# First k-step in column halves, second k-step's loads in halves, seven warm-up matmuls

**Profiler page.** How to read it: one execution, slowest core, us unless ns; L and a number is a source line. 1 busy time by engine, 2 the same in 40 slices (tenths; PEclk the granted TensorE clock), 3 DMA queues, 4 the chain that set the end, 5 groups by cost and what they waited for, 6 DMA issues and landing times.

```text
span 171.1 us, 2119 instructions
## 1 busy us (share of the span) xinstructions
PE 164.5 (96%) x746; PEld 134.9 (79%) x746; DVE 97.2 (57%) x173; ACT 77.7 (45%) x163; POOL 70.6 (41%) x79
## 2 busy tenths in 40 slices
PE   7999999999999999999999999999999999999970
PEld 2688888888888888888888888888888888888960
DVE  0787475622369969111379969011389879035792
ACT  2688557823741378014741477015151573113641
POOL 1001902972950398603940498504000593003821
PEclk9999999999999999999999999999999999999997
DMA  3999887063316964390303855430003766520041
GB/s 93 315 380 430 330 249 290 0 245 123 124 48 249 214 228 163 99 326 30 123 0 71 215 206 203 139 152 0 0 0 99 175 220 242 164 86 0 6 184 61
DMA packets 12923, 26.88 MB, mean 157 GB/s; under 512 B 1264, under 2 KB 5104, under 8 KB 12528
## 3 DMA queue, kind: packets, MB, share of 16 engines
q1 hardware_dynamic: 12768, 26.61, 46.6%
q10 hardware_dynamic: 144, 0.13, 0.2%
HBM read 19.40 MB, written 7.34 MB: 156 GB/s over the span
## 4 chain that ended last, share of the span: by engine, by line
PE 96%; ACT 1%; issue 1%; DVE 0%; POOLq 0%; POOL 0%; ACTq 0%
PE work L536 16%; PE work L535 16%; PE work L534 16%; PE gate L536 13%; PE gate L535 13%; PE gate L534 13%; PE gate L702 3%; PE work L553 1%; PE work L563 1%; PE work L558 1%; PE gate L579 1%; PE gate L574 1%; PE gate L570 1%; PE work L629 1%; POOLq L65 0%
## 5 line engine op out<-in xcount | busy, mean ns | idle before, releaser
L323 POOL TENSOR_TENSOR rows<-v,rows 128x512 f32<-128x512 f32 x11 | 14.3, 1296 | 47.5 <-DVE v L799 47.4
L748 DVE TENSOR_TENSOR ct_lo<-work,ct_hi 128x512 fp32r<-128x512 f32 x8 | 5.5, 692 | 30.3 <-ACT ct_hi L461 30.3
L534 PE MATMUL gate<-wg_hi,xt_hi 128*128 128x512 f32 (+1 forms) x60 | 22.6, 377 | 0.0
L536 PE MATMUL gate<-wg_hi,xt_lo 128*128 128x512 f32 (+1 forms) x60 | 22.5, 375 | 0.0
L535 PE MATMUL gate<-wg_lo,xt_hi 128*128 128x512 f32 (+1 forms) x60 | 22.5, 375 | 0.0
L305 POOL TENSOR_TENSOR ctxt_lo<-ctxt_raw,ctxt_hi 128x512 fp32r<-128x512 f32 x8 | 13.9, 1754 | 16.3 <-ACT ctxt_hi L397 16.3
L461 ACT ACTIVATE ct_hi<-work 128x512 fp32r<-128x512 f32 x8 | 4.8, 598 | 33.1 <-PE work L536 33.1
L420 ACT ACTIVATE z<-z 128x512 f32<-128x512 f32 (+1 forms) x17 | 10.1, 601 | 19.7 <-DVE z L791 19.7
L305 POOL TENSOR_TENSOR ctx_lo<-ctx_raw,ctx_hi 128x512 fp32r<-128x512 f32 x8 | 10.1, 1288 | 20.5 <-ACT ctx_hi L406 20.5
L305 POOL TENSOR_TENSOR xt_lo<-xt_raw,xt_hi 128x512 fp32r<-128x512 f32 x12 | 15.2, 1299 | 7.5 <-ACT xt_hi L415 7.2
L444 ACT ACTIVATE prob<-work,neg_max 128x512 f32<-128x512 f32 x16 | 10.9, 688 | 12.7 <-DVE neg_max L775 12.7
(11 more groups left out here) (95 smaller groups left out, 398.4 us busy)
## 6 DMA issues: line engine op xcount, KB each, us to landing
rows<-x_dram SPq DMA_DIRECT2D x4, 1024.0 KB, 5.8
out_dram<-rows SPq DMA_DIRECT2D x15, 256.0 KB, 2.1
xt_raw<-x_t_dram SPq DMA_DIRECT2D x3, 1024.0 KB, 4.8
blocks<-raw_then_blocks SPq DMA_DIRECT2D x24, 128.0 KB, 2.3
raw_then_blocks<-blocks SPq DMA_DIRECT2D x6, 512.0 KB, 4.1
ctxt_raw<-ctx_t_dram SPq DMA_DIRECT2D x4, 512.0 KB, 4.5
ctx_raw<-ctx_dram SPq DMA_DIRECT2D x4, 512.0 KB, 5.8
xt_raw<-x_t_dram SPq DMA_DIRECT2D x4, 256.0 KB, 5.1
```

What stands on the lines that cost most here:

```text
L323: nc.gpsimd.tensor_tensor(rows[:, n, cols], v[:, n % 2, cols], rows[:, n, cols], ALU.add)\
L534: nc.tensor.matmul(bank, w_hi, m_hi, start=start, stop=False)
L536: return nc.tensor.matmul(bank, w_lo, m_hi, start=False, stop=stop)
L748: nc.vector.tensor_tensor(lo, whole, hi.bitcast(F32), ALU.subtract).then_inc(done, 1)
```

**Starting point.**

| what | value |
|---|---|
| median of three runs | 173.34 us (173.12 to 173.54) |
| the profiled execution's own time | 172.94 us |
| its span in the profile | 171.1 us |
| TensorE matmuls (PE) | 164.5 us busy, 96% of the span |
| weight loads of TensorE (PEld) | 134.9 us, 79% |
| VectorE (DVE) | 97.2 us, 57% |
| ScalarE (ACT) | 77.7 us, 45% |
| GpSimd (POOL) | 70.6 us, 41% |
| chain that ended last | PE 96%, ACT 1%, issue 1% |
| DMA from 3.0 to 4.0 us | share 0.67, 152 GB/s |
| DMA from 4.0 to 5.0 us | share 0.89, 314 GB/s |

**Task.**

```python
memory_proj = einsum("bme,de->bmd", memory, W_mem)
scores = einsum("bnd,bmd->bnm", x, memory_proj) / sqrt(D)
attn = softmax(scores, axis=-1)
memory_context = einsum("bnm,bmd->bnd", attn, memory_proj)
gate = sigmoid(einsum("bnf,df->bnd", concat([x, memory_context]), W_gate) + b_gate)
fused = x + gate * memory_context
out = fused * rsqrt(mean(fused ** 2, axis=-1) + 1e-6) * norm_w
```

**Patch.** The loads of the first k-step's x and gate weights are issued as two column halves of 256 (128 KB each, rows of 1 KB), in a new order; the second k-step's are issued as two halves that count on one semaphore. ScalarE, VectorE and TensorE work on the first k-step in two passes over 256 columns, with semaphores of their own for the first pass; from the second k-step on they work on whole tiles as before. The warm-up has seven matmuls instead of ten.

```diff
-        WARM_UP = 10
+        WARM_UP = 7
...
+    FIRST, SECOND = slice(0, N // 2), slice(N // 2, N)
...
-            for k in range(KD):
+            sp.dma_start(xt_raw[:, 0, FIRST], x_t[0, :, 0, FIRST]).then_inc(xt00_loaded, 16)
+            sp.dma_start(wm_raw[:, 0, :], w_mem[:, 0, :]).then_inc(wm_loaded[0], 16)
+            sp.dma_start(wgt_raw[:, 0, FIRST], w_gate_t[:, 0, FIRST]).then_inc(wg10_loaded, 16)
+            sp.dma_start(xt_raw[:, 0, SECOND], x_t[0, :, 0, SECOND]).then_inc(xt0_loaded[0], 16)
+            sp.dma_start(wgt_raw[:, 0, SECOND], w_gate_t[:, 0, SECOND]).then_inc(wg1_loaded[0], 16)
+            for cols in (FIRST, SECOND):
+                sp.dma_start(xt_raw[:, 1, cols], x_t[0, :, 1, cols]).then_inc(xt0_loaded[1], 16)
+            sp.dma_start(wm_raw[:, 1, :], w_mem[:, 1, :]).then_inc(wm_loaded[1], 16)
+            for cols in (FIRST, SECOND):
+                sp.dma_start(wgt_raw[:, 1, cols], w_gate_t[:, 1, cols]).then_inc(wg1_loaded[1], 16)
+            for k in range(2, KD):
                 sp.dma_start(xt_raw[:, k, :], x_t[0, :, k, :]).then_inc(xt0_loaded[k], 16)
                 sp.dma_start(wm_raw[:, k, :], w_mem[:, k, :]).then_inc(wm_loaded[k], 16)
                 sp.dma_start(wgt_raw[:, k, :], w_gate_t[:, k, :]).then_inc(wg1_loaded[k], 16)
...
+            xt0_first_part(0, FIRST, xt00_loaded, xt00_hi_done)
+            wg1_first_part(0, FIRST, wg10_loaded, wg10_hi_done)
+            xt0_first_part(0, SECOND, xt0_loaded[0], xt_hi_done)
+            wg1_first_part(0, SECOND, wg1_loaded[0], wg1_hi_done)
+            for k in range(1, KD):
+                xt0_first_part(k, slice(0, N), xt0_loaded[k], xt_hi_done)
+                act.wait_ge(wm_loaded[k], 16)
+                nc.scalar.activation(wm_hi[:, k, :], wm_raw[:, k, :], ACT.Copy).then_inc(wm_hi_done, 1)
+                wg1_first_part(k, slice(0, D), wg1_loaded[k], wg1_hi_done)
...
+            def first_xw(k, cols, start, x_hi, x_ready, count):
+                pe.wait_ge(x_hi, count)
+                for e in range(KE):
+                    es = slice(e * P, (e + 1) * P)
+                    nc.tensor.matmul(xw_bank[e][:, cols], wm_hi[:, k, es], xt_hi[:, 0, k, cols],
+                                     start=start, stop=False)
...
             def first_products():
...
+                pe.wait_ge(wm0_hi_done, 1)
+                first_xw(0, FIRST, True, xt00_hi_done, xt00_ready, 1)
+                first_gates(0, FIRST, True, wg10_hi_done, wg10_ready, 1)
+                first_xw(0, SECOND, False, xt_hi_done, xt_ready, 1)
+                first_gates(0, SECOND, False, wg1_hi_done, wg1_ready, 1)
+                for k in range(1, KD):
+                    pe.wait_ge(wm_hi_done, k)
+                    first_xw(k, slice(0, N), False, xt_hi_done, xt_ready, k + 1)
+                    first_gates(k, slice(0, D), False, wg1_hi_done, wg1_ready, k + 1)
...
+            dve.wait_ge(wm0_hi_done, 1)
+            remainder(wm_lo[:, 0, :], wm_raw[:, 0, :], wm_hi[:, 0, :], wm_ready)
+            xt0_remainder(0, FIRST, xt00_hi_done, 1, xt00_ready)
+            wg1_remainder(0, FIRST, wg10_hi_done, 1, wg10_ready)
+            xt0_remainder(0, SECOND, xt_hi_done, 1, xt_ready)
+            wg1_remainder(0, SECOND, wg1_hi_done, 1, wg1_ready)
```

More of the change, by code:

```diff
@@ L131, in bass_gated_cross_attention @@
         xt0_loaded = [sem(f"xt0_loaded{k}") for k in range(KD)]
+        xt00_loaded = sem("xt00_loaded")
+        wg10_loaded = sem("wg10_loaded")
         wg1_loaded = [sem(f"wg1_loaded{k}") for k in range(KD)]
@@ L142, in bass_gated_cross_attention @@
         wm0_hi_done = sem("wm0_hi_done")
+        xt00_hi_done = sem("xt00_hi_done")
+        xt00_ready = sem("xt00_ready")
+        wg10_hi_done = sem("wg10_hi_done")
+        wg10_ready = sem("wg10_ready")
         wm_hi_done = sem("wm_hi_done")
@@ L378, in _, with loads, xt0_first_part, wg1_first_part @@
         def _(act):
[L380 to L387, removed]
+            def loads(k):
+                return 2 if k == 1 else 1
+            def xt0_first_part(k, cols, loaded, done):
+                act.wait_ge(loaded, 16 * loads(k))
+                nc.scalar.activation(xt_hi[:, 0, k, cols], xt_raw[:, k, cols], ACT.Copy).then_inc(done, 1)
+            def wg1_first_part(k, cols, loaded, done):
+                act.wait_ge(loaded, 16 * loads(k))
+                nc.scalar.activation(wg1_hi[:, k, cols], wgt_raw[:, k, cols], ACT.Copy).then_inc(done, 1)
+            xt0_first_part(0, FIRST, xt00_loaded, xt00_hi_done)
[7 more added lines that the diff above has]
+                wg1_first_part(k, slice(0, D), wg1_loaded[k], wg1_hi_done)
             for k in range(KD):
@@ L541, in xw_part @@
                                xt_hi[:, b % 2, k, :], xt_lo[:, b % 2, k, :], k == 0, k == KD - 1)
-            def first_products():
[L545 to L580, removed]
@@ new lines, in first_xw @@
+            def first_xw(k, cols, start, x_hi, x_ready, count):
[4 more added lines that the diff above has]
+                                     start=start, stop=False)
+                pe.wait_ge(wm_ready, k + 1)
+                for e in range(KE):
+                    es = slice(e * P, (e + 1) * P)
+                    nc.tensor.matmul(xw_bank[e][:, cols], wm_lo[:, k, es], xt_hi[:, 0, k, cols],
+                                     start=False, stop=False)
+                pe.wait_ge(x_ready, count)
+                for e in range(KE):
+                    es = slice(e * P, (e + 1) * P)
+                    last = nc.tensor.matmul(xw_bank[e][:, cols], wm_hi[:, k, es], xt_lo[:, 0, k, cols],
+                                            start=False, stop=k == KD - 1)
+                    if k == KD - 1:
+                        last.then_inc(xw_done, 1)
@@ new lines, in first_gates @@
+            def first_gates(k, cols, start, w_hi, w_ready, count):
+                pe.wait_ge(w_hi, count)
+                for n in range(2):
+                    ns = slice(n * P, (n + 1) * P)
+                    nc.tensor.matmul(gate[n][:, cols], xt_hi[:, 0, k, ns], wg1_hi[:, k, cols],
+                                     start=start, stop=False)
+                for n in range(2):
+                    ns = slice(n * P, (n + 1) * P)
+                    nc.tensor.matmul(gate[n][:, cols], xt_lo[:, 0, k, ns], wg1_hi[:, k, cols],
+                                     start=False, stop=False)
+                pe.wait_ge(w_ready, count)
+                for n in range(2):
+                    ns = slice(n * P, (n + 1) * P)
+                    nc.tensor.matmul(gate[n][:, cols], xt_hi[:, 0, k, ns], wg1_lo[:, k, cols],
+                                     start=False, stop=False)
@@ L752, in _, with xt0_remainder, wg1_remainder @@
             nc.vector.tensor_copy(wm_hi[:, 0, :], wm_raw[:, 0, :]).then_inc(wm0_hi_done, 1)
[L753 to L763, removed]
+            def xt0_remainder(k, cols, hi_done, count, ready):
+                dve.wait_ge(hi_done, count)
+                remainder(xt_lo[:, 0, k, cols], xt_raw[:, k, cols], xt_hi[:, 0, k, cols], ready)
+            def wg1_remainder(k, cols, hi_done, count, ready):
+                dve.wait_ge(hi_done, count)
+                remainder(wg1_lo[:, k, cols], wgt_raw[:, k, cols], wg1_hi[:, k, cols], ready)
+            dve.wait_ge(wm0_hi_done, 1)
[4 more added lines that the diff above has]
+            wg1_remainder(0, SECOND, wg1_hi_done, 1, wg1_ready)
+            for k in range(1, KD):
+                xt0_remainder(k, slice(0, N), xt_hi_done, k + 1, xt_ready)
+                dve.wait_ge(wm_hi_done, k)
+                remainder(wm_lo[:, k, :], wm_raw[:, k, :], wm_hi[:, k, :], wm_ready)
+                wg1_remainder(k, slice(0, D), wg1_hi_done, k + 1, wg1_ready)
             for k in range(KD):
```

**Estimate beforehand.** The prediction took TensorE, busy 96% of the span, to bound the kernel. The second k-step starting 0.34 us earlier gave 173.34 - 0.34 = 173.0 us, with a range of 172.3 to 174.1 us.

**After the run.** The kernel now needs 1.3% more time.

The change makes the kernel 1.3% slower: a median of 175.7 us (174.61 to 176.37 in six runs) against 173.25 us (173.12 to 173.54), a ratio of 1.0133 with a 95% interval of 1.0105 to 1.0162. The profiled execution after took 176.37 us, the longest of its six; its span is 174.3 us, 3.2 us more than before.

A forecast was written before the change was run, and what follows sets the result against it.

The forecast's parts named there:

- the rest follows without new gaps: Behind the second k-step: its start 0.34 us earlier, near 8.0 us, carries through to the end, giving 173.0 us.
- The first half: First and second k-step: first product near 4.9 us, first step ending near 7.8 us, second starting near 8.0 us.
- The gain that the forecast counted: Second k-step's start on TensorE: near 8.0 us instead of 8.34 us, 0.34 us earlier.
- The named rival: Second k-step's loads: 1 KB rows move more slowly, w_mem 1.0 us later, kernel 174.0 us; no own chance, slower overall 0.30.
- The idle gap: TensorE ahead of first product: seven warm-ups end near 4.2 us, late clock rise costs up to 1 us; no chance given.

**Why the prediction was wrong.**

**The main cause.** The change adds four load starts to SyncE's queue, each about 0.47 us, ahead of everything that is loaded after the second k-step. The third and fourth k-step's loads and memory were issued 1.6 to 1.9 us later and taken up by ScalarE up to 4.0 us later, TensorE waited for them, and the first scores began 2.97 us later than before. Four extra starts of 1 KB each, put into the kernel before with nothing else changed, made it 175.16 us against 173.19 us, again with TensorE waiting at the fourth k-step and the scores; that is 1.97 us of the measured 2.45 us (175.7 against 173.25 us). The computation in halves with whole loads and ten warm-ups cost 0.44 us (173.63 against 173.19 us); the two together are 2.41 us. The Trainium skill, "DMA: Bandwidth & Descriptors", section "Issuing engines are not separate DMA queues", says that starting DMAs from several engines saves only the sequencer's time, "which is usually small relative to the DMA itself". One start is small here too, 0.47 us beside the 10.48 us that memory took to land, but four in a row ahead of everything else were not: with four of the halves started from ScalarE's queue, the fourth k-step's gate weights were taken up at 12.01 us instead of 15.94 us (11.97 us before), and the DMA rate from 8 to 12 us went from 238 back to 367 GB/s.

**The step that failed.** The prediction let the second k-step wait for its own loads and then said "the rest follows without new gaps". It read how late the second k-step's w_mem was ready (7.99 us) and never asked how late the loads behind it would be issued. SyncE's starts of before stand back to back from 0.74 us to 7.69 us; four more push the whole row. The slack was there to be read: the fourth k-step's gate weights were taken up for rounding at 11.97 us, were ready 0.63 us later, and the matmuls that use them began at 15.14 us, 2.5 us behind that. For this load the issue delay of 1.9 us alone would have fitted; the 4.0 us that came of it did not. The scores had less slack: the remainder of xw that they begin with was ready near 18.2 us (taken up at 17.49 us, 0.70 us of work), 1.0 us ahead of their start at 19.22 us, and the rest of the gate weights, which ScalarE takes up ahead of xw, was issued 1.7 us later (8.28 against 6.60 us). So by these numbers (an estimate, with each landing shifted by its issue) the issue delay alone would have held up the scores by some 0.6 us.

**The first half held.** The first product was forecast near 4.9 us and came at 4.29 us; the second k-step was forecast near 8.0 us and started at 8.15 us. The 24 half matmuls of the first k-step ran at the forecast 0.12 us each from the third pair on. The gain that the forecast counted, 0.34 us, was there as 0.19 us at the second k-step; 0.04 us of it was left at the third, and at the fourth the kernel was 0.98 us behind.

**The named rival was the wrong one.** The strongest way to the slower side was said to be that 1 KB rows move more slowly and bring the second k-step's w_mem 1.0 us late. It was taken up 0.11 us later (7.68 against 7.57 us). With the kernel before loading the same four tiles in 1 KB rows, and nothing else changed, the time was 173.11 us against 173.31 us, ratio 0.9996 (0.9984 to 1.0008). Rows of half the width cost nothing here; starts do.

**The idle gap.** The forecast feared that seven warm-ups leave TensorE idle and the clock low, for up to 1 us. In the profiled execution of the changed kernel there is no such gap: the halves arrive so early that the first product follows the warm-up, and its first pairs alone are slow (4.29 and 4.89 us, 0.60 us for two, against 0.24 us from the third pair on). Where the first product comes later, the danger is real and larger than feared: with the gate weights' four half loads started from ScalarE's queue, an idle time of 0.54 us was followed in one execution by a first k-step at half the pace, the 1.2 GHz level, up to 9.8 us; it took 5.17 us instead of 2.87 us. But a gap does not always do it: in the one execution traced with whole loads, 0.91 us of idle time was followed by the full pace from 6.88 us on. With whole loads and seven warm-ups the times fell into two groups, near 173.65 and 175.0 us; with ten they lay from 173.35 to 173.92 us. So the upper group goes with the shorter warm-up; that it is the clock there was not traced. How much of the changed kernel's own spread (174.61 to 176.37 us) comes from the clock was not measured.

**What stays open.** The issue delay is 1.9 us, the last gate weights came 4.0 us late. The other 2 us go with the low DMA rate from 8 to 12 us, which appears with extra starts on SyncE and not with narrow rows or with starts on ScalarE's queue. While the row of starts lasted, the rate was lower than behind it, before and after the change (302 and 381 GB/s before, 239 and 325 GB/s after), and after the change the row ended at 11.51 us instead of 8.92 us. Nor is the further delay the same in every run: with each of four loads started as two of 64 partitions, the last gate weights were issued 3.43 us later than before and taken up 3.46 us later, though the rate was as low (250 GB/s). Whether the starts slow the transfers, or the slow transfers hold up the starts, these runs do not show.

**What to carry to other kernels.**

Cutting the first load in two brings its first half sooner, but each cut is one more start on the issuing queue, and the loads behind it pay. Before cutting, write down the issue times of the whole row of loads and the slack of the last consumer, not only those of the load that is cut; and where a cut is wanted, start part of the row from another engine's idle queue. That took away the late loads here, but not one of these kernels was faster than the one before; the best of ten executions with ScalarE's queue took 173.6 us. Shorten the warm-up only with proof that the first product follows it at once: an idle gap can leave the matmuls at half their pace for the whole first stage, and, as the two groups of times suggest, in some executions only, so that the median of a few runs hides it.

**What was not expected of the hardware.**

Four starts that moved 4 KB in all went with as low a DMA rate from 8 to 12 us as the changed kernel's four extra starts (239 and 238 GB/s against 362 GB/s). In the kernel whose loads were cut into starts of 64 partitions, SyncE took about 0.60 us for each of the first two starts instead of some 0.4 us; but its W_mem loads of 128 partitions took 0.58 and 0.59 us too, so the number of partitions is not shown to be the reason. And in the run with gate-weight starts on ScalarE's queue the granted clock reads 1.00 from 8 to 12 us, though the matmuls start at the 1.2 GHz pace up to 9.8 us: at the head of this kernel the pace of the matmuls is the surer sign. The Trainium skill, "TensorE: Matmul & The Clock Gate", section "Part 1: The HAM clock gate (the "warmup" mystery)", says that the number of slow matmuls varies from run to run with the same kernel; the two groups of times with whole loads and seven warm-ups would fit that, but no trace of the upper group shows it.
